# Attention stage on one core: turned probabilities in two buffers, and the context matmuls of a head issued later in the head

### Which function is being tuned?

```python
xn = _layernorm(x, axis=-1)
...
scores = jnp.einsum('bhqd,bhkd->bhqk', q, k)
rel_q = jnp.einsum('bhld,lrd->bhlr', q, pos_emb)
rel_k = jnp.einsum('bhrd,lrd->bhlr', k, pos_emb)
scores = (scores + rel_q + rel_k) / jnp.sqrt(jnp.asarray(D, scores.dtype))
probs = jax.nn.softmax(scores, axis=-1)
ctx = jnp.einsum('bhqk,bhkd->bhqd', probs, v)
ctx = ctx.transpose(0, 2, 1, 3).reshape(B, S, E)
h = ctx @ Wo + bo + hidden_states
...
x = x + s * g
```

### Which lines change?

`probsT` becomes two buffers, chosen by the group's parity and both laid out alike. The semaphore that told of a finished context of eight heads now counts finished groups; its waits are restated in groups, and the first copy of each group on ScalarE and on VectorE waits until the context of the group two before is done. TensorE issues a head's context matmuls behind its second turned quarter, not ahead of its first score. VectorE scales the context behind the fourth copy of a group's last head, not behind the second.

```diff
@@ -1099,7 +1099,7 @@
         vs = [sb(f"vs{i}", [P, ST, 2 * HG * 2 * D]) for i in range(2)]
         sm = [sb(f"scores{i}", [P, ST, S]) for i in range(HG)]
         least = sb("row_least", [P, HG, ST])
-        pT = sb("probsT", [P, HG, ST, S])
+        pT = [sb(f"probsT{i}", [P, HG, ST, S]) for i in range(2)]
         es = sb("exp_sum", [P, 2, ST, 2 * HG])
         er = sb("exp_recip", [P, ST * 2 * HG])
         ex = sb("recip_spread", [P, 2, ST, P])
@@ -1120,7 +1120,7 @@
         s_vs = [sem(f"v_loaded{i}") for i in range(2)]
         s_sc, s_su, s_e = sem("scores_done"), sem("scores_taken"), sem("exp_done")
         s_pt, s_pa, s_pd = sem("probs_turned"), sem("probsT_by_act"), sem("probsT_by_dve")
-        s_pv, s_inv, s_er = sem("ctx_done"), sem("sums_inverted"), sem("recips_spread")
+        s_cx, s_inv, s_er = sem("group_ctx_done"), sem("sums_inverted"), sem("recips_spread")
         s_bc, s_rc, s_ct = sem("recip_rows_done"), sem("recip_rows_taken"), sem("ctxT_ready")
         s_wo, s_hh, s_st = sem("wo_done"), sem("out_summed"), sem("out_stat_steps")
         s_seed, s_norm, s_pl = sem("root_seeded"), sem("out_normed"), sem("pool_steps")
@@ -1130,7 +1130,7 @@
 
         def turned(g, k, r):
 
-            return pT[:, k, r] if g % 2 == 0 else pT[:, r, k]
+            return pT[g % 2][:, k, r]
 
         block = ctx.enter_context(nc.Block())
 
@@ -1152,7 +1152,7 @@
                     for c in range(0, LT, 2):
                         sp.dma_start(rq[j][:, c:c + 2], src[:, c:c + 2]).then_inc(s_rq[j], 16)
                     if j == 2 and g % 2 == 0:
-                        after(sp, s_pv, g // 2 - 1)
+                        after(sp, s_cx, g - 2)
                         src = t["va"][b * S:(b + 1) * S].rearrange("(t p) e -> p t e", p=P)
                         sp.dma_start(vs[g // 2 % 2][:], src[:, :, g // 2 % NO * E:(g // 2 % NO + 1) * E]).then_inc(s_vs[g // 2 % 2], 16)
 
@@ -1245,6 +1245,8 @@
                                      accum_out=es[:, g // 2 % 2, i, 2 * j + g % 2:2 * j + g % 2 + 1]).then_inc(s_e, 1)
 
             def take(n, r):
+                if n % HG == 0 and r == 0:
+                    after(act, s_cx, n // HG - 1)
                 act.wait_ge(s_pt, n * ST + r + 1)
                 nc.scalar.copy(turned(n // HG, n % HG, r), pt[r % 2][:]).then_inc(s_pa, 1)
 
@@ -1280,6 +1282,8 @@
                                                ALU.add, ALU.min, least[:, j, i:i + 1]).then_inc(s_su, 1)
 
             def take(n, r):
+                if n % HG == 0 and r == 1:
+                    after(dve, s_cx, n // HG - 1)
                 dve.wait_ge(s_pt, n * ST + r + 1)
                 nc.vector.tensor_copy(turned(n // HG, n % HG, r), pt[r % 2][:]).then_inc(s_pd, 1)
 
@@ -1298,7 +1302,7 @@
 
             def scale_ctx(o):
                 b = o // NO
-                dve.wait_ge(s_pv, o + 1)
+                dve.wait_ge(s_cx, 2 * o + 2)
                 dve.wait_ge(s_rc, o + 1)
                 after(dve, s_wo, (b - 1) * 2)
                 nc.vector.tensor_tensor(cT[b % 2][:, o % NO], cx[o % 2][:], rc[:], ALU.mult).then_inc(s_ct, 1)
@@ -1340,7 +1344,7 @@
                         score(n + AHEAD, i)
                     if i % 2:
                         take(n, i)
-                    if j == 3 and i == 1 and g and g % 2 == 0:
+                    if j == 3 and i == 3 and g and g % 2 == 0:
                         scale_ctx(g // 2 - 1)
                 if j == 0 and g and g % 2 == 0:
                     take_recips(g // 2 - 1)
@@ -1392,8 +1396,8 @@
                     v = vs[o % 2][:, r, (g % 2 * HG + k) * 2 * D:(g % 2 * HG + k + 1) * 2 * D]
                     last = nc.tensor.matmul(cx[o % 2][32 * k:32 * (k + 1)], v, turned(g, k, r), start=(r == 0 and g % 2 == 0),
                                             stop=(r == ST - 1 and g % 2 == 1), skip_group_check=True)
-                if r == ST - 1 and g % 2:
-                    last.then_inc(s_pv, 1)
+                if r == ST - 1:
+                    last.then_inc(s_cx, 1)
 
             def recip_rows(o):
                 pe.wait_ge(s_er, o + 1)
@@ -1423,11 +1427,11 @@
             for n in range(HEADS):
                 b, h, g, j = n // H, n % H, n // HG, n % HG
                 for i in range(ST):
-                    if i == 0 and g:
-                        context(g - 1, j)
                     if n + AHEAD < HEADS:
                         score(n + AHEAD, i)
                     turn(n, i)
+                    if i == 1 and g:
+                        context(g - 1, j)
                 if j == 3 and g % 2:
                     recip_rows(g // 2)
                 if b and h in PROJECTS:
```

### Where does the old version spend its time?

How to read it: one execution, slowest core, us unless ns; L and a number is a source line. 1 busy time by engine, 2 the same in 40 slices (tenths; PEclk the granted TensorE clock), 3 DMA queues, 4 the chain that set the end, 5 groups by cost and what they waited for, 6 DMA issues and landing times. The chain is left out here.

```text
span 2176.3 us, 32607 instructions
## 1 busy us (share of the span) xinstructions
PE 1668.5 (77%) x11256; PEld 1215.5 (56%) x11256; DVE 1132.0 (52%) x3004; ACT 1032.8 (47%) x2029; POOL 624.4 (29%) x708
## 2 busy tenths in 40 slices
PE   6757420178988989869898998858888989889881
PEld 3324210067777777757787777735555555555550
DVE  6655525013344433324444333358887888888870
ACT  3424204034432334424342443437887887887860
POOL 1343351211111111111111111125024535535535
PEclk9878555598999999989998999979999999999995
DMA  5564475699999889889999899789879889889831
GB/s 197 174 231 151 130 217 135 196 256 299 317 314 342 289 301 297 291 298 333 323 326 310 293 314 305 255 311 354 261 252 319 293 265 309 293 278 325 295 116 39
DMA packets 247732, 576.93 MB, mean 265 GB/s; under 512 B 40016, under 2 KB 86608, under 8 KB 246160
## 3 DMA queue, kind: packets, MB, share of 16 engines
q1 hardware_dynamic: 201856, 414.22, 57.3%
q0 software_dynamic: 44560, 152.23, 22.1%
q10 hardware_dynamic: 1152, 8.39, 1.0%
HBM read 371.27 MB, written 203.42 MB: 264 GB/s over the span
## 5 line engine op out<-in xcount | busy, mean ns | idle before, releaser
L976 DVE TENSOR_TENSOR rel_out<-rl,rel_tile 128x1024 f32<-128x1024 f32 x256 | 308.0, 1222 | 250.0 <-PE rl L1028 173.1
L1244 ACT ACTIVATE scores<-scores,row_least 128x512 f32<-128x512 f32 x512 | 365.7, 717 | 23.8 <-DVE row_least L1278 20.5
L1278 DVE CUSTOM_DVE_ANT_1 scores<-sc,rq 128x512 f32<-128x512 f32 x512 | 336.6, 687 | 29.9 <-issue 28.0
L1380 PE MATMUL pt<-ident,scores 128*128 128x128 f32 x2048 | 323.0, 281 | 36.2 <-ACT probsT L1249 17.3
L953 ACT COPY rel_tile<-rl 128x1024 f32<-128x1024 f32 x256 | 249.6, 1017 | 210.6 <-PE rl L1028 172.0
L1049 PE MATMUL up<-rowsT,w 128*128 128x256 f32 x1280 | 330.0, 403 | 4.1 <-DMA w<-in_w 4.1
L1062 PE MATMUL dn<-w,hid 128*128 128x256 f32 x1280 | 328.4, 402 | 0.0
L961 ACT ACTIVATE hid<-up,b 128x256 f32<-128x256 f32 x320 | 134.1, 470 | 399.2 <-PE up L1049 398.6
L1380 PEld LDWEIGHTS pt<-ident,scores 128*128 128x128 f32 x2048 | 250.5, 145 | 112.8 <-DVE probsT L1284 50.5
L1049 PEld LDWEIGHTS up<-rowsT,w 128*128 128x128 f32 x1280 | 243.2, 200 | 33.5 <-issue 4.5
L1062 PEld LDWEIGHTS dn<-w,hid 128*128 128x128 f32 x1280 | 243.6, 201 | 29.2
(11 more groups left out here) (184 smaller groups left out, 1732.8 us busy)
## 6 DMA issues: line engine op xcount, KB each, us to landing
scratch_rel<-rel_out SPq DMA_DIRECT2D x256, 512.0 KB, 8.7
rq<-scratch_rel SPq DMA_DIRECT2D x256, 512.0 KB, 5.2
w<-in_w POOLq DMA_DIRECT2D x80, 1024.0 KB, 10.8
krows_sb<-scratch_stack SPq DMA_DIRECT2D x768, 64.0 KB, 5.4
scratch_parts<-part SPq DMA_DIRECT2D x96, 128.0 KB
by_head<-scratch_parts SPq DMA_DIRECT2D x16, 768.0 KB, 5.7
scratch_stack<-by_row SPq DMA_DIRECT2D x4, 3072.0 KB
qrows_sb<-scratch_stack SPq DMA_DIRECT2D x192, 64.0 KB, 8.2
```

What stands on the lines that cost most here:

```text
L976: nc.vector.tensor_tensor(out[n % SRING][:], rl[r][:].rearrange("p a (b s) -> p (a b) s", s=TILE), both[:, u * UN:(u + 1) * UN], ALU.add). ...
L1244: nc.scalar.activation(sm[j][:, i], sm[j][:, i], ACT.Exp, bias=least[:, j, i:i + 1], scale=-1.0, accum_out=es[:, g // 2 % 2, i, 2 * j + g ...
L1278: nc.vector.tensor_tensor_reduce(sm[j][:, i].rearrange("p (c s) -> p c s", c=LT), sc[i % 2][:].rearrange("p (c s) -> p c s", c=LT), rq[j][ ...
L1380: last = nc.tensor.transpose(pt[r % 2][:, i * P:(i + 1) * P], sm[n % HG][:, i, r * P:(r + 1) * P], ident[:])
```

### How long did it take before?

| what | value |
|---|---|
| device time, median of 3 runs | 2171.78 us (2170.81 to 2174.97) |
| span of the profiled execution | 2176.3 us |
| TensorE busy, whole span | 1668.5 us (77%) |
| VectorE busy, whole span | 1132.0 us (52%) |
| ScalarE busy, whole span | 1032.8 us (47%) |
| 1560 to 1800 us (in the attention): TensorE, VectorE, ScalarE busy of 240 us | 217.66, 198.56, 193.61 us |
| the same stretch: granted TensorE clock, DMA share | 0.98, 0.87 |

### What did the forecast say?

The prediction took a loop between TensorE and VectorE to bound the attention. It summed 41 us from group starts and 7 us from projection steps, less about 14 us back, to some 34 us less: 2138 us, range 2116 to 2161.

### What happened to the run time?

Faster: a run takes 1.6% less time than it did.

The changed kernel took 2141.74 us (median of 4 runs, 2132.37 to 2150.48) against 2173.38 us for the kernel before (2170.81 to 2176.80): a ratio of 0.9843, 95% interval 0.9805 to 0.9880, so 32 us or 1.6% less, faster beyond the interval (which, as a time, runs from 26 to 42 us less).

A forecast was written before the change was run, and what follows sets the result against it.

The forecast's parts named there:

- The main cause: Attention, group starts: the context waits for VectorE's last copy, so copy and next score start 2.44 us apart, not 1.10.
- 31 group starts of 1.34 us, 41 us: Attention, group starts: with two buffers the context comes after two turns, so the extra 1.34 us goes, about 41 us.
- 0.5 us of idle time stays in each: Plain heads: the context still stands in a loop of the same members, so 0.5 us idle only moves to the middle.
- the projection steps leaving the loop bring 7 us: Heads with projection steps: these leave the TensorE-VectorE loop, winning about 1 us in each of seven batches, 7 us.
- VectorE's side work inside the new loop, 14 us: Behind the last copy: scaling, reciprocals and statistics enter the loop and steps hidden in group stalls come out, about 14 us back.
- The way to a slower kernel: Mid-head context delays third turn and ScalarE: 0.55 us over 128 heads costs 70 us, about 2201 us; slower has chance 0.08.

### Why was the prediction right in its sum, and which steps were off?

The forecast was 2138 us (2116 to 2161), and 2141.74 us were measured. The sum held, but three of its terms did not, and that their errors cancelled is luck. Below, four heads are a group, so a group starts at heads 0, 4, 8 and 12 of the 16 heads of a batch. The gap is the time from the start of VectorE's copy of a head's last quarter to that of its first score for the next head. A head's time runs from VectorE's first score in it to that in the next head, as a mean over the second to seventh batch.

**The main cause was the one named.** The context of a new group waited for VectorE's last copy of the group before, and stood ahead of every score that VectorE needed next. With only the context of each group's first head moved behind the second turned quarter, the kernel took 2147.0 us against 2177.7 us, 31 us where the whole change brought 32; with the two buffers but the context in its old place it took 2179.3 us, no change. The gap ahead of head 0 fell from 2.44 to 1.09 us.

**The size of that term was too large: 31 group starts of 1.34 us, 41 us.** Moving the context there alone brought 31 us (24 to 37 us by the 95% interval). The 1.34 us were right for the gap ahead of head 0. But the context then opens a gap in the middle of a group's first head. In the changed kernel that is so in heads 0 and 8, where the copy of the second quarter and the third score stood 0.61 us apart before and 0.93 to 1.04 us after, so that these two heads together take 9.39 us and not 8.58. And ahead of head 8, where VectorE has side work behind the copy, the gap fell only from 2.87 to 2.16 us. One part of the gain was not in the forecast: ahead of head 4 TensorE sat idle for 1.83 us in seven of the eight batches, and in four of these its granted clock then fell, to 0.50 at the least. There the gap was 3.03 to 3.48 us, in the other three 2.39 us; after the change it is 1.21 us in all seven.

**The other heads were sized too small: 0.5 us of idle time stays in each, and the projection steps leaving the loop bring 7 us.** Moving the context in the heads that do not begin a group, alone, brought 11 us (2167.2 us), and outside heads 14 and 15 its batch was 4.79 us shorter. A plain head went from 4.17 us to 3.87 us (heads 1 and 2 together 8.33 to 7.73), near the 3.69 us that VectorE's six operations take back to back; the idle time did not merely move. Heads 9 and 10, which have projection steps, went from 9.97 to 8.97 us. On top of the late group starts the other heads still added only 1 us (32 for 31), within the noise, since heads 14 and 15 took back most of what they won.

**The largest loss was not in the sum.** The forecast put all that is given back on VectorE's side work inside the new loop, 14 us. No run takes that work by itself, so this size stays open: head 13 with its statistics took 5.11 us for 4.75, and the gap ahead of head 8 is 1.07 us longer than that ahead of head 0. What the sum lacked is heads 14 and 15 of every batch, 12.92 us for 11.59, or a loss of about 2.7 us if one leaves out the 1.35 us that the gap ahead of the next batch's head 0 won. There ScalarE is held by the SiLU gate and two table loads of 1.28 us. The context used to give TensorE something to do in that wait, and behind the second turn it cannot start. TensorE sat idle for 1.86 us, not 0.74, and then ran at a granted clock of 0.50 to 0.56 for some us (eight context matmuls in up to 1.94 us, not 1.06). With the context of these two heads alone put back ahead of the head, the kernel took 2123.3 us, about 19 us less than the whole change, and the clock stayed at 1.00 there. With the SiLU replaced by a copy, which loads no tables, the kernel before took 2166.5 us and the changed one 2111.4 us: the change was then worth 55 us. So the late context costs there only together with ScalarE's stall. How much of the 2.7 us is the longer wait and how much the lower clock, no run separates. The wait was 1.86 us in every batch; in the three of the six averaged ones where the clock came back sooner the two heads took 12.4 us, in the others 13.4 us, so about 1 us there goes with the clock.

**The way to a slower kernel was half there.** It said that the context in mid-head would delay the turns and ScalarE's work in all 128 heads. In most heads it did not: ScalarE's waits for a turn halved, from 102.2 to 50.6 us. It held where ScalarE was already late, in two heads of sixteen.

**What stays open.** Head 5's time differs between batches after the change, from 4.81 to 6.77 us. It is a wait of VectorE at its end, ahead of the first score of the next head: in one batch 2.65 us, though TensorE had made that score 2.15 us before VectorE took it. The median landing time of the loads of the relative part (`rq`) went from 5.2 to 7.5 us, and around that wait it was 11.9 us. A late load would look like this, but no run took it apart.

### What carries over to other kernels?

A batch of TensorE work that needs an engine's very last result should not stand ahead of the work that this engine needs next: issue the latter first, with a buffer more, and most of the wait goes (2.44 us became 1.09 us here). Then look at each kind of head or tile by itself: the place that is best for most can be the worst where another engine stalls. Here the same context matmuls, moved out of a wait for ScalarE in two heads of sixteen, cost about 19 us. A sum that comes out right may be made of terms that cancel, so split the change and measure the parts before you build on it.

### What did the runs show of the hardware?

- A short idle time can cost more than itself. In the attention behind its first batch, TensorE's granted clock was 0.97 on average after (0.98 before, 1.00 with heads 14 and 15 early). At head 15 TensorE waited for ScalarE (4.88 us busy of the 8 us from 1756 to 1764 us), and from 1764.0 to 1767.2 us the granted clock was 0.52, about the lower of its two levels, 1.2 GHz for 2.4, though TensorE was busy throughout. The clock fell there in all seven batches, with waits of 1.2 to 1.3 and of 1.86 us close together; with the context of these two heads early the second wait was 0.74 us, and it fell in none of the seven. Nor is the wait alone decisive: in the kernel before, behind the same idle time of 1.83 us ahead of head 4, the clock fell in four batches and stayed in three, and where it fell VectorE's gap there was 0.6 to 1.1 us longer. The Trainium skill, "TensorE: Matmul & The Clock Gate", Part 1, says that the clock is gated by how busy the array has been and knows only these two levels. The trace agrees: eight context matmuls took 1.94 us at a granted clock of 0.50 (1842.3 to 1844.2 us) and 1.06 us at 1.00 (1848.4 to 1849.5 us).
- A change of function on ScalarE cost two table loads of 1.28 us, and nothing more that the timeline shows: the SiLU starts 1.29 us after its table load does, and the exponent 1.29 us after the second load. The Trainium skill, "ScalarE: Activation LUTs", section "What ACT_TABLE_LOAD costs", puts a load at about 1283 ns and adds a drain of about 1380 ns for each switch. The load agrees; the drain does not show here, and the measurement decides.
